# A four-layer graph network: the last layer's tiles at 125 nodes, its edge weight in the one-hot product, its sums kept in SBUF

### What does this kernel compute?

```python
def head(w1, bb1, w2, bb2, a1, aab1, a2, aab2):
    feats = jnp.maximum(x @ w1 + bb1, 0.0) @ w2 + bb2              # 64 per head
    x_cat = jnp.concatenate([feats[row], feats[col], elem[:, None]], axis=1)
    hid = jnp.maximum(x_cat @ a1 + aab1, 0.0)                      # 129 per head
    e1 = jax.nn.leaky_relu((hid @ a2 + aab2)[:, 0], negative_slope=0.2)
    w = jnp.exp(e1 - jnp.max(e1))
    pooled = jax.ops.segment_sum(w[:, None] * feats[col], row, num_segments=n)
    row_sum = jax.ops.segment_sum(w, row, num_segments=n) + 1e-10
    return pooled / row_sum[:, None]
```

### What was edited?

The last layer's tiles hold 125 nodes, so 25 tiles hold 3125 and a one-hot matrix has three rows left over. Those rows take the three bf16 parts of the edge weight, and the matching three rows of `ae_rt` take the parts of its row of `A1`; the separate product of the two goes. `sort_edges` finds tile and place within it by a division instead of a shift. `att_nodes` works on 625 columns at a time, is unrolled, reads `X` without a copy and stores each tile on its own. In the merge the sums of all 25 tiles stay in SBUF; each slot's sum is added to its tile, whose number is read into a register. ScalarE scales two of the four heads, the one-hot matrix is made one group ahead, and `acc3` is no longer there. `att_out` divides in SBUF and goes through DRAM to come back from tiles of 125 to tiles of 128.

```diff
 # att_scores
-                for j in range(PARTS):
-                    sp.dma_start(EW[PARTS * j:PARTS * (j + 1), h, :, :],
-                                 ew[bass.ds(n, 1), :, :, :].rearrange("a k c n -> (a k) c n")).then_inc(s_ew[h], 16)
+            def lengths(n, h):
+                sp.dma_start(S[TN:, h, :, :], ew[bass.ds(n, 1), :, :, :].rearrange("a k c n -> (a k) c n")).then_inc(s_ew[h], 16)
...
-                            pe.matmul(o, S[:, h, k, :], RT[:, j, bass.ds(tiles[k], 1), u].rearrange("p a w -> p (a w)"),
-                                      start=j == 0, stop=False)
-                        m = pe.matmul(o, EW[:, h, k, :], V[:, u], start=False, stop=True)
+                            m = pe.matmul(o, S[:, h, k, :], RT[:, j, bass.ds(tiles[k], 1), u].rearrange("p a w -> p (a w)"),
+                                          start=j == 0, stop=j == PARTS - 1)
 # att_merge, VectorE
-                ch(dve.tensor_copy(KC[:, h, :, :], LK[:, bass.ds(n * RING, RING), :]))
-                ch.run(dve.tensor_tensor(S[:, h, :, :], K["iof"][:, :].unsqueeze(1).broadcast_to([P, RING, P]),
-                                         KC[:, h, :, 0:1].broadcast_to([P, RING, P]), ALU.is_equal))
+            def same(n, h):
+                dve.tensor_tensor(S[:, h, :, :], K["iof"][:, :].unsqueeze(1).broadcast_to([P, RING, P]),
+                                  LC[:, bass.ds(n * RING, RING)].unsqueeze(2).broadcast_to([P, RING, P]), ALU.is_equal).then_inc(s_s, 1)
...
-                for k in range(RING):
-                    dve.tensor_tensor(M[:, h, k, 0:PF].rearrange("p (h o) -> p h o", h=PH),
-                                      F[:, h, k, :].rearrange("p (h o) -> p h o", h=PH),
-                                      M[:, h, k, PF:].unsqueeze(2).broadcast_to([P, PH, PO]), ALU.mult).then_inc(s_m, 1)
+                dve.tensor_tensor(M[:, h, :, 0:VW].rearrange("p k (h o) -> p k h o", h=VH),
+                                  F[:, h, :, 0:VW].rearrange("p k (h o) -> p k h o", h=VH),
+                                  M[:, h, :, PF:PF + VH].unsqueeze(3).broadcast_to([P, RING, VH, PO]), ALU.mult).then_inc(s_md, 1)
...
-                    dve.scalar_tensor_tensor(out=O[:, h, k, :], in0=before, scalar=KC[:, h, k, 1:2], in1=PS[k][:, 512 * h:512 * h + PW],
-                                             op0=ALU.mult, op1=ALU.add).then_inc(s_acc, 1)
+            def tiles_of(n):
+                _, tiles = nc.values_load_multi_w_load_instructions(TI[0:1, bass.ds(n * RING, RING)], engines=[mybir.EngineType.DVE],
+                                                                    min_val=0, max_val=TILES - 1)
+                return tiles
+            def add(n, h, k, tile):
+                dve.wait_ge(s_mg, RING * n + k + 1 + 2 * RING)
+                dve.wait_ge(s_acc, RING * n + k + 2 * RING)
+                dve.sem_inc(s_taken, 1)
+                o = OUT[:, bass.ds(tile, 1), :].rearrange("p a w -> p (a w)")
+                dve.tensor_tensor(o, o, PS[k][:, 512 * h:512 * h + PW], ALU.add).then_inc(s_acc, 1)
...
+                    messages(n, h, turn)
+                    adds(n - 1, 1 - h)
+                    same(n + 1, 1 - h)
 # att_merge, ScalarE
+                for k in range(RING):
+                    for q in range(VH, PH):
+                        act.activation(M[:, h, k, q * PO:(q + 1) * PO], F[:, h, k, q * PO:(q + 1) * PO], ACT.Copy,
+                                       scale=M[:, h, k, PF + q:PF + q + 1]).then_inc(s_ma, 1)
 # att_out
-                pool.indirect_dma_start(out=AC[:, t, :], out_offset=None, in_=T["acc3"],
-                                        in_offset=bass.IndirectOffsetOnAxis(ap=K["last3"][:, t:t + 1], axis=0)).then_inc(s_in[t // ST], 16)
+            for j in range(NST):
+                sp.wait_ge(s_o, j + 1)
+                sp.dma_start(T["att"][j * SN:(j + 1) * SN, :].rearrange("(t p) d -> p t d", p=TN),
+                             O[0:TN, j * ST:(j + 1) * ST, :]).then_inc(s_out, 16)
+            for j in range(NST):
+                sp.wait_ge(s_out, 16 * NST)
...
+                sp.dma_start(XO[:, j * ST:end, :], T["att"][j * SW:end * P, :].rearrange("(t p) d -> p t d", p=P)).then_inc(s_in[j], 16)
 # sort_edges, of both sorts
-            ch(dve.tensor_scalar(I[:, :], keyi[:, 0:CHUNKS], 7, None, ALU.logical_shift_right))
+            ch(dve.tensor_scalar(I[:, :], keyf[:, :], 1.0 / width, None, ALU.mult))
             ch(dve.tensor_copy(TF[:, :], I[:, :]))
+            ch(dve.scalar_tensor_tensor(out=LF[:, :], in0=TF[:, :], scalar=-float(width), in1=keyf[:, :], op0=ALU.mult, op1=ALU.add))
+            ch(dve.tensor_scalar(POS[:, :], LF[:, :], 0.0, None, ALU.is_lt))
...
 # att_nodes
-                sp.dma_start(v[bass.ds(j, 1), :, :, :].rearrange("a p t w -> (a p) t w"), CB[:, :, :]).then_inc(s_out, 16)
+            for t in range(TILES):
+                sp.wait_ge(s_cb, t + 1)
+                sp.dma_start(T["att_col"][t * TN:(t + 1) * TN, :], CB[0:TN, t % 2, :]).then_inc(s_out[t % 2], 16)
```

More of the change, by code:

```diff
@@ L54 @@
 SLOTS = 416
+TN = 125
+SN = ST * TN
+HALFN = 3 * TN
+RESTN = SN - HALFN
 PAIR = 2 * P
@@ L378, in build_counts, with sort_edges @@
     sem.clear()
-def sort_edges(nc, A, K, PS, name, keyi, keyf, otherf, shift, slots, addr, rec, last=None):
+def sort_edges(nc, A, K, PS, name, keyf, otherf, width, shift, slots, addr, rec):
     sem = Semaphores(nc)
@@ L415, in _ @@
                                   K["io25"][:, :].unsqueeze(1).broadcast_to([P, B, TILES]), ALU.is_equal).then_inc(s_one, 1)
-            ch(dve.tensor_scalar(I[:, :], keyi[:, 0:CHUNKS], P - 1, None, ALU.bitwise_and))
-            ch(dve.tensor_copy(LF[:, :], I[:, :]))
+            if width < P:
+                ch(dve.tensor_scalar(POS[:, :], keyf[:, :], float(NODES), None, ALU.is_lt))
+                ch(dve.scalar_tensor_tensor(out=LF[:, :], in0=LF[:, :], scalar=1.0, in1=POS[:, :], op0=ALU.add, op1=ALU.mult))
+                ch(dve.tensor_scalar(LF[:, :], LF[:, :], 1.0, None, ALU.subtract))
+                ch(dve.tensor_tensor(OF[:, :], otherf[:, :], POS[:, :], ALU.mult))
+            else:
+                ch(dve.tensor_copy(OF[:, :], otherf[:, :]))
             dve.wait_ge(s_ew, 16)
-            for w, x in enumerate((otherf, keyf, LF, EW)):
+            for w, x in enumerate((OF, TF, LF, EW)):
                 ch.run(dve.tensor_copy(rec[:, :, w], x[:, :]))
@@ L1011, in open_targets @@
     Q, NPAIR = SLOT1 // 4, SLOT1 // 2
-    with nc.sbuf_tensor("ot_l", [P, SLOT1, 4], F32) as L, nc.sbuf_tensor("ot_r", [P, NPAIR], F32) as R, \
-            nc.sbuf_tensor("ot_i", [P, NPAIR], I32) as I, nc.sbuf_tensor("ot_lr", [Q, 4, P], BF16) as LR, nc.Block() as block:
+    with nc.sbuf_tensor("ot_l", [P, SLOT1, 4], F32) as L, nc.sbuf_tensor("ot_r", [P, NPAIR], F32) as R, nc.sbuf_tensor("ot_lr", [Q, 4, P], BF16) as LR, nc.Block() as block:
         @block.sync
@@ L1719, in _ @@
             norm_vector(dve, K, N)
[L1720 to L1723, removed]
             dve.wait_ge(s_w, 16 * NLOAD)
-            dve.sem_inc(s_taken, 1)
-            ch.reset()
-            def rows(j):
+            ch(dve.tensor_copy(VP[:, 0, :], VR))
+            ch(dve.tensor_tensor(VR, VR, VP[:, 0, :], ALU.subtract))
+            ch(dve.tensor_copy(VP[:, 1, :], VR))
@@ L1735, in rows @@
                     dve.sem_inc(s_free[2], 1)
[L1736 to L1748, removed]
@@ L1749, in _ @@
-            rows(NST - 1)
+                    ch(dve.tensor_copy(part(0), RB[0:TN, 0, :]))
+                    ch(dve.tensor_tensor(RB[0:TN, 1, :], RB[0:TN, 0, :], part(0), ALU.subtract))
+                    ch(dve.tensor_copy(part(1), RB[0:TN, 1, :]))
+                    ch(dve.tensor_tensor(part(2), RB[0:TN, 1, :], part(1), ALU.subtract))
         @block.scalar
@@ L1756, in _ @@
             act.wait_ge(s_w, 16 * NLOAD)
-            act.sem_inc(s_taken, 1)
             def copy(k, n, out, s_done, before, func=ACT.Copy, **kw):
                 act.wait_ge(s_full[k], n)
-                for a, b in HALVES:
+                for a, b in HALVESN:
                     act.activation(out[:, b], PS[k][:, a], func, **kw).then_inc(s_done, 1)
@@ L1764, in copy, with turned @@
                 act.sem_inc(s_free[k], 1)
-            def rows(j):
+            def turned(j):
                 for kb in range(2):
-                    copy(kb, 2 * j + 1, XT[:, kb, :], s_xt, 4 * j + 2 * kb)
-            def units(j, h, turn):
+                    act.wait_ge(s_full[kb], 2 * j + 1)
+                    for a, b in HALVES:
+                        act.activation(XT[:, kb, j * SW + b.start:j * SW + b.stop], PS[kb][:, a], ACT.Copy).then_inc(s_xt, 1)
+                    act.wait_ge(s_xt, 4 * j + 2 * kb + 2)
+                    act.sem_inc(s_free[kb], 1)
+            turned(0)
+            for j in range(NST):
                 for hp in range(2):
@@ L1776, in units, with turn @@
```

(144 more changed lines are left out.)

174 lines of the change are left out of this document (70 added, 104 removed).

### Where does the old version spend its time?

The page is one execution under the profiler, slowest core; times in us unless marked ns, Lnnn a source line. Parts: engine busy times, 40 slices in busy tenths (PEclk is TensorE's granted clock), DMA queues, the critical chain, the costliest instruction groups (busy, mean ns, idle before and its releaser), DMA issues. The chain is left out here.

```text
span 6831.4 us, 90830 instructions
## 1 busy us (share of the span) xinstructions
PE 4158.5 (61%) x25073; PEld 2691.4 (39%) x25074; DVE 3651.1 (53%) x6351; ACT 1468.1 (21%) x6180; POOL 2356.9 (35%) x2112
## 2 busy tenths in 40 slices
PE   1111111887951111277777879999876999995553
PEld 1111100655731111255554546666554333333332
DVE  3444438334237999777764322222233666667776
ACT  0000011101121111377751000000022555552000
POOL 3777740755700000266630443322100444440001
PEclk9999999988985555688888989999998555556776
DMA  6333310422313111366652332122212788885665
GB/s 208 62 60 57 62 8 1 123 82 78 98 48 108 29 29 29 97 193 191 191 115 82 115 108 63 58 87 64 78 34 73 252 260 261 259 261 171 201 203 153
DMA packets 582663, 794.75 MB, mean 116 GB/s; under 512 B 200123, under 2 KB 477186, under 8 KB 581546
## 3 DMA queue, kind: packets, MB, share of 16 engines
q1 hardware_dynamic: 337866, 449.81, 20.5%
q0 software_dynamic: 157744, 310.23, 17.8%
q10 hardware_dynamic: 86960, 33.59, 2.1%
HBM read 619.41 MB, written 174.03 MB: 116 GB/s over the span
## 5 line engine op out<-in xcount | busy, mean ns | idle before, releaser
L1087 POOL DMA_INDIRECT ge_g<-gat_src,ge_ix x444 | 421.3, 949 | 1224.1 <-PEq L1192 952.6
L372 POOL DMA_INDIRECT counts<-val,idx x392 | 650.0, 1658 | 235.8 <-issue 129.5
L551 PE MATMUL ps<-dc_c,dg_tab 128*128 128x384 f16 x2500 | 694.1, 330 | 50.1 <-DMA dg_tab<-tab 41.7
L1984 POOL DMA_INDIRECT as_c<-att_col,ae_ix x416 | 427.8, 1028 | 830.0 <-POOLq L119 356.7
L2068 PE MATMUL ps<-ae_rt,as_st 128*128 x2496 | 687.4, 414 | 25.2 <-issue 25.2
L552 PE MATMUL ps<-dc_c,dg_tab 128*128 128x256 f16 x2500 | 686.6, 276 | 0.0
L987 DVE CUSTOM_DVE_ANT_0 gm_junk<-gm_ab,gm_mask 128x3200 bf16<-128x3200 f32 x200 | 684.5, 3488 | 0.0
L1214 PE MATMUL ps<-ge_m,ge_s 128*128 128x260 f32 x1776 | 496.7, 446 | 184.6 <-ACT ge_m L1185 176.7
L351 PE MATMUL ps<-ones,same 128*128 128x1 bf16 x3136 | 124.6, 165 | 767.1 <-DVEq L322 767.1
L2046 ACT ACTIVATE as_j<-as_y 128x129 f32<-128x129 f32 x1664 | 493.4, 298 | 384.5 <-DVE as_y L2019 383.9
L1393 POOL DMA_INDIRECT list<-rec,addr x392 | 387.4, 988 | 422.1 <-POOLq L119 234.9
(11 more groups left out here) (322 smaller groups left out, 7236.5 us busy)
## 6 DMA issues: line engine op xcount, KB each, us to landing
gin_c<-counts SPq DMA_DIRECT2D x75, 800.0 KB, 5.7
dc_c<-counts SPq DMA_DIRECT2D x75, 800.0 KB, 5.0
acc<-aw_o SPq DMA_DIRECT2D x104, 520.0 KB
spill<-as_c SPq DMA_DIRECT2D x208, 256.0 KB, 5.2
aw_f<-spill SPq DMA_DIRECT2D x104, 512.0 KB, 4.4
rows<-src_row SPq DMA_DIRECT2D x49, 512.0 KB
rows<-dst_row SPq DMA_DIRECT2D x49, 512.0 KB
counts<-zeros SPq DMA_DIRECT2D x25, 800.0 KB, 14.0
```

The costliest lines, as they stand in the source:

```text
L372: pool.indirect_dma_start(out=T["counts"], out_offset=bass.IndirectOffsetOnAxis(ap=IX[:, h, k:k + 1], axis=0), in_=VA[:, h, k:k + 1], in_o ...
L551: pe.matmul(ps[:, 0:HALF], w, C[:, q, s % ST, 0:HALF], start=first, stop=end, skip_group_check=True)
L1087: pool.indirect_dma_start(out=G[:, n % 2, k, :], out_offset=None, in_=T["gat_src"], in_offset=bass.IndirectOffsetOnAxis(ap=IX[:, c:c + 1], ...
L1984: pool.indirect_dma_start(out=C[:, k, :], out_offset=None, in_=T["att_col"], in_offset=bass.IndirectOffsetOnAxis(ap=IX[:, c:c + 1], axis=0 ...
```

### How long did it take before?

| | |
|---|---|
| time, median of 3 runs | 6831.88 us (6831.56 to 6833.82) |
| profiled execution: its own time | 6833.37 us |
| profiled execution: its span | 6831.4 us |
| mean granted TensorE clock | 0.811 of full speed |
| TensorE busy | 4158.5 us, 61% of the span |
| VectorE busy | 3651.1 us, 53% |
| ScalarE busy | 1468.1 us, 21% |
| GpSimd busy | 2356.9 us, 35% |
| moved by DMA | 794.75 MB, mean 116 GB/s |

### What did the forecast say?

The prediction took TensorE, then the DMA engines, to bound the score stage and VectorE the merge; gains of 116 + 129 + 12 = 257 us gave 6575 us, range 6500 to 6655.

### Did it help?

Faster: a run takes 3.4% less time than it did.

The changed kernel takes 6603.09 us (median of 4 runs, 6598.53 to 6606.45); the kernel before took 6832.66 us beside it (6831.56 to 6833.82). The ratio is 0.9664 with a 95% interval of 0.9647 to 0.9680, 229.6 us less. The profiled execution has a span of 6599.2 us against 6831.4 us, 232.2 us less, and both timelines can be cut at the same operations.

| from ... to | before | after | difference |
|---|---|---|---|
| start ... first one-hot of the score stage | 5279.4 | 5268.6 | -10.8 |
| ... first operation on the weights (score stage) | 915.9 | 759.7 | -156.3 |
| ... first comparison of the merge (weights; after: zeroing too) | 16.8 | 22.8 | +6.0 |
| ... end of the last add (merge) | 546.0 | 474.1 | -72.0 |
| ... first statistics of the last normalisation (output) | 46.6 | 47.6 | +1.0 |

What follows compares the result with a forecast made beforehand.

Steps and rivals of the forecast that it cites:

- TensorE sets the slot, and losing two matmuls of eight frees the stage: Score stage: TensorE never stops, eight matmuls make 2.16 us a slot; dropping the edge-weight product leaves TensorE 1.62 us.
- The slot then stops at 1.88 us: Score stage: DMA engines, 0.82 busy or 1.77 us of a 2.16 us slot, keep it at 1.88 us; 116 us gained.
- The merge's group falls from 5.24 to 4.0 us: Merge, paced by VectorE: comparison, products and adds 3.8 us plus 0.2 us of register loads; 129 us gained over 104 groups.
- The output saves 12 us, half given back by the zeroing: End of the layer, 52 us: five stores and five loads replace 25 gathers, saving perhaps 12 us; zeroing sums returns half.
- Node tiles and copies against more work in the sorts, 6 us: Shorter node tiles and missing copies, against extra vector work in both sorts, counted as 6 us gained.
- The way to the other side: Register loads before VectorE's adds stretch merge groups to 6.2 us, transfers keep slots at 2.16 us; near 6920 us; slower: 0.03.

### Why the time came out as it did

The main cause of the gain is the edge-weight product that is gone. In the score stage of the kernel before, TensorE was busy all of 700 us at a granted clock of 0.50 and set 2.16 us a slot. With this product alone taken out of the kernel before, and all loads left as they were, the kernel took 6673.6 us in place of 6833.7: 160 us of the 230. The rest is the merge, 72 us in the traces: VectorE's four products became one operation of half the size, ScalarE doing the other half, the small copy went, and the comparison was made earlier. These parts of the merge were not tried singly; their sizes are read from the two timelines.

The prediction was 6575 us with a range of 6500 to 6655; measured were 6603.1 us. That the total came within 28 us is partly luck: the score stage gave 40 us more than forecast and the merge 57 us less, and the two misses mostly cancel. Point by point:

- *TensorE sets the slot, and losing two matmuls of eight frees the stage.* Right, and shown by the run with the product alone out, which has the changed kernel's pace, 1.78 us a slot against 1.80.
- *The slot then stops at 1.88 us, because the DMA engines are 0.82 busy and the bytes stay, 116 us gained.* The size was near, 1.80 us and 156 us in the traces. The reason was wrong. With the same stores written from another tile, so that the gather buffers come free sooner, the slot fell to 1.39 us and the DMA engines moved 404 GB/s; the kernel took 6431.8 us. The slot stops at 1.80 us because each of eight gather buffers is held through a gather of 6.0 us and a store of 5.8 us. A DMA share of 0.82 was read as a limit on bytes; it is a share of time with packets under way, and it reached 1.04 in that run.
- *The merge's group falls from 5.24 to 4.0 us, 129 us gained, with some 0.2 us for the register loads.* This is the step that failed, in size: a group took 4.56 us and the merge gained 72 us. The term that was mis-sized is the register loads: VectorE stands 0.83 and 1.10 us in turn before the first add of a group, not 0.2. The other terms held: comparison and products together 1.3 us where 1.4 were forecast, four adds 2.37 us where it was 2.4. With the tile numbers fixed and no register loads the kernel took 6493.5 us, 110 us less, and a group 3.40 us; there four adds take 2.1 us, so addressing by registers seems to have a price too.
- *The output saves 12 us, half given back by the zeroing.* It saved nothing: from the last add to the last normalisation it took 47.6 us where it took 46.6, and the way to the merge grew by 6.0 us, of which the zeroing of the sums is 5.5 us. The 52 us that the forecast started from began 7 us before the merge's last add. Five stores that must all land before the loads start are no shorter than 25 gathers.
- *Node tiles and copies against more work in the sorts, 6 us.* It was 10.8 us by the first one-hot of the score stage, not split further.

After the result a second limit of the merge was supposed, its two load buffers, since ScalarE waited 193 us for loads. Four buffers changed nothing: 6606.2 us. The loads were late because VectorE freed the buffer late. Only without the register loads do four buffers bring 19 us, from 6493.5 to 6474.3 us.

The way to the other side, a group of 6.2 us and slots at 2.16 us, did not come. The gap before the adds is there, 0.97 us on the mean, but the group lost more elsewhere: from the start of the comparison to the end of the products 1.2 us, and 0.6 us from the first add to the next comparison.

### What carries over to other kernels?

A row of idle time named after a transfer says who came last, not who was at fault: follow what released the transfer before adding buffers. A busy share of the DMA engines is not a limit on bytes until a run with the same bytes and looser buffers fails to be faster; a buffer's round, filling plus emptying, divided by the number of buffers, is the first thing to work out. Numbers read into registers stand in the engine's own row: here loading four of them and addressing by them cost VectorE 1.2 us in a group of 4.6.

### What did the hardware show beyond that?

TensorE's granted clock was 0.50, its lower level of 1.2 GHz, through 700 us in which it was busy all the time; with a quarter of the matmuls gone and 0.61 busy it was granted 0.76, with the product alone out of the kernel before 0.77. The Trainium skill, in TensorE: Matmul & The Clock Gate, section What's actually happening, says that the default state is throttled and activity releases the throttle; this trace has the opposite order, less busy and a higher clock. Why was not tried. Over the merge the granted clock went from 0.83 to 0.99 when the register loads were left out and a group fell from 4.56 to 3.40 us.

The Trainium skill, in DMA: Bandwidth & Descriptors, section Latency and other measured facts, gives about 600 ns as the floor of a tensor_load. The gap in which four tile numbers are read into registers, 0.83 and 1.10 us in turn, lies above that; whether such a reading is a tensor_load, no run here shows. Adds at an address from a register follow 0.65 us apart, though each lasts 0.43 us; at fixed addresses four of them take 2.10 us, which is 0.56 us apart.
